# Layer 1 of a four-layer graph network: the sources' score parts are copied by ScalarE and added by VectorE instead of being added by identity products on TensorE

## What was changed

The four columns of score parts of each ring tile are no longer added on TensorE. In a new step function ScalarE waits until the group's tiles have landed, reads the four ring slots into registers, and copies 128 x 4 values for each item into a buffer of two chunks; it does so for each of the 112 groups, after it has made the turned one-hots of the group two steps on. VectorE, once in each chunk, adds the mask to the copied parts (128 x 128 values) and then adds the result to the destinations' parts in PSUM, where it had one such addition before. TensorE's score products are then a single product for each item, and TensorE no longer reads the ring's slots and no longer waits for the tiles to land.

```diff
--- before.py
+++ after.py
@@ -204,14 +204,15 @@
         w2 = late[:, 6 * D:8 * D].rearrange("p (n d) -> p n d", n=2)
         b1 = sb("b1", [P, 2])
         of_late = 8 * D
+        stg_flat = stg[:, :, :, :].rearrange("p b n d -> p (b n d)")
         exp_rows = score_w[:, of_late:of_late + 2 * CH * 8].rearrange("p (n i f) -> p n i f", n=2, f=8)
         sc, minus_d, starts_b, seg_max = (score_w[:, of_late + (4 + n) * P:of_late + (5 + n) * P] for n in range(4))
+        source_parts = stg_flat[:, 864:864 + 2 * P].rearrange("p (n i h) -> p n i h", n=2, h=H)
         smalls = of_late + 8 * P
         head_of, fore_aft = score_w[:, smalls:smalls + H], score_w[:, smalls + H:smalls + H + 2]
         drop = score_w[:, smalls + H + 2:smalls + H + 3]
         any_reset = score_w[:, smalls + H + 3:smalls + H + 4]
         pick_item = score_w[:, smalls + 8:smalls + 8 + CH]
-        stg_flat = stg[:, :, :, :].rearrange("p b n d -> p (b n d)")
         reset1, fwd, rev = stg_flat[:, 0:P + 1], stg_flat[:, 132:132 + P], stg_flat[:, 264:264 + P + 1]
         row_vals = stg_flat[:, 396:396 + 3 * CH]
         carries = stg_flat[0:H, 492:492 + 68]
@@ -321,6 +322,7 @@
         s_hot = sem("broadcast_onehot_steps")
         s_spread4 = sem("group_scores")
         s_prods = sem("group_rows_weighted")
+        s_parts = sem("source_parts_taken")
         s_tails = sem("group_tails_set")
         s_w2 = sem("layer2_weights_in")
         s_w3 = sem("layer3_weights_in")
@@ -743,6 +745,17 @@
                         if g % 2 == 1 and g // 2 + 2 < NG4 // 2:
                             broadcast_nodes(g // 2 + 2)
 
+                    def take_source_parts(g):
+                        at = group_values(mybir.EngineType.Activation, item_slots, g, 0, G, 0, RT1 - 1)
+                        tiles = act.value_load(item_slots[0:1, g, G:G + 1], min_val=1, max_val=NT)
+                        c = g * G // CH
+                        if c >= 2 and g % (CH // G) == 0:
+                            act.wait_ge(*visit(c - 2, 1))
+                        act.wait_ge(s_landed, tiles + NT)
+                        for k in range(G):
+                            ins = act.copy(source_parts[:, c % 2, (g * G + k) % CH, :], ring1[:, bass.ds(at[k] * W1C + D, H)])
+                        ins.then_inc(s_parts, 1)
+
                     def starts_for_turn(c):
                         if c:
                             act.wait_ge(*piece(c - 1, 1))
@@ -772,6 +785,8 @@
                             set_tails(step - LAG)
                         if step + 2 < NG4:
                             turned_onehots(step + 2)
+                        if step < NG4:
+                            take_source_parts(step)
                         if step % (CH // G) == CH // G - 1 and step // (CH // G) < NCH:
                             starts_for_turn(step // (CH // G))
                         if step >= LAG - 1 and (step - LAG + 1) % (CH // G) == 0 and (step - LAG + 1) // (CH // G) < NCH:
@@ -1100,16 +1115,12 @@
                     pe.wait_ge(s_xe, len(GROUPS))
 
                     def group_scores(g):
-                        at = group_values(mybir.EngineType.PE, item_slots, g, 0, G, 0, RT1 - 1)
                         j = node_tiles(mybir.EngineType.PE, tab1, g * G, NV)
-                        tiles = pe.value_load(item_slots[0:1, g, G:G + 1], min_val=1, max_val=NT)
                         if g % (CH // G) == 0 and g * G // CH >= 2:
                             pe.wait_ge(*visit(g * G // CH - 2, 1))
                         pe.wait_ge(s_hot, 2 * g + 2)
-                        pe.wait_ge(s_landed, tiles + NT)
                         for k in range(G):
-                            pe.matmul(score_at(g * G + k), onehT[:, g % SL, k, :], ad[:, bass.ds(j[k], 1), :].rearrange("p o h -> p (o h)"), start=True, stop=False)
-                            mm = pe.matmul(score_at(g * G + k), ident[:, :], ring1[:, bass.ds(at[k] * W1C + D, H)], start=False, stop=True)
+                            mm = pe.matmul(score_at(g * G + k), onehT[:, g % SL, k, :], ad[:, bass.ds(j[k], 1), :].rearrange("p o h -> p (o h)"), start=True, stop=True)
                         mm.then_inc(s_spread4, 1)
 
                     def turn_scores(c):
@@ -1647,9 +1658,12 @@
 
                     def clamp_scores(c):
                         i = c * CH
+                        dve.wait_ge(s_parts, (c + 1) * (CH // G))
+                        parts = source_parts[:, c % 2, :, :].rearrange("p i h -> p (i h)")
+                        ch.link(dve.tensor_tensor(parts.rearrange("p (i h) -> p i h", h=H), parts.rearrange("p (i h) -> p i h", h=H),
+                                                  tab1["ok"][:, i:i + CH].unsqueeze(2).to_broadcast([P, CH, H]), ALU.add))
                         dve.wait_ge(s_spread4, (c + 1) * (CH // G))
-                        ch.link(dve.tensor_tensor(sc.rearrange("p (i h) -> p i h", h=H), PS[:, 4 + c % 2, 0:P].rearrange("p (i h) -> p i h", h=H),
-                                                  tab1["ok"][:, i:i + CH].unsqueeze(2).to_broadcast([P, CH, H]), ALU.add))
+                        ch.link(dve.tensor_tensor(sc, PS[:, 4 + c % 2, 0:P], parts, ALU.add))
                         dve.scalar_tensor_tensor(sc, sc, 0.2, sc, ALU.mult, ALU.max).then_inc(s_scan, 1)
 
                     def scan_rows_alone(c):
```

## What the kernel has to compute

```python
def gat_conv(h, src, dst, W, att_src, att_dst, gat_b, n):
    xh = (h @ W).reshape(n, H, C)                       # H = 4, C = 32
    a_src = jnp.einsum('nhc,hc->nh', xh, att_src)
    a_dst = jnp.einsum('nhc,hc->nh', xh, att_dst)
    alpha = jax.nn.leaky_relu(a_src[src] + a_dst[dst], NEG_SLOPE)
    amax = jax.ops.segment_max(alpha, dst, num_segments=n)
    alpha = jnp.exp(alpha - amax[dst])
    denom = jax.ops.segment_sum(alpha, dst, num_segments=n)
    alpha = alpha / denom[dst]
    msg = xh[src] * alpha[:, :, None]
    out = jax.ops.segment_sum(msg, dst, num_segments=n)
    return out.reshape(n, H * C) + gat_b
```

## The kernel as it stood

| what | value |
|---|---|
| time, median of 3 runs | 3343.1 us (3335.89 to 3348.01) |
| the profiled execution: its own time, its span | 3341.91 us, 3339.8 us |
| busy share of the span: PE, PEld, DVE, ACT, POOL | 64%, 57%, 50%, 26%, 56% |
| layer 1 from 943 to 1225 us (282 us): PE, DVE, ACT, POOL busy | 271.96, 153.29, 77.84, 184.04 us |
| granted TensorE clock in that stretch | 0.50 |
| the same in layer 1 from 1225 to 1315 us (90 us), where no gather is left | 75.16, 61.98, 9.98, 0.00 us, clock 0.52 |
| the 416 gathers of layer 0 (L622) start from, to | 10.7, 533.4 us |

### One profiled run, no edit

How to read it: one execution, slowest core, us unless ns; L and a number is a source line. 1 busy time by engine, 2 the same in 40 slices (tenths; PEclk the granted TensorE clock), 3 DMA queues, 4 the chain that set the end, 5 groups by cost and what they waited for, 6 DMA issues and landing times.

```text
span 3339.8 us, 47432 instructions
## 1 busy us (share of the span) xinstructions
PE 2124.4 (64%) x10462; PEld 1894.7 (57%) x10463; DVE 1667.4 (50%) x4761; ACT 882.8 (26%) x2229; POOL 1856.8 (56%) x1913
## 2 busy tenths in 40 slices
PE   5554445599999995455777787736667544444452
PEld 3443335589999995324677777735556233333342
DVE  5665445345555557654444444465555633333335
ACT  2222222322222220211222222219993200000012
POOL 7777773477667720005777777715551067777730
PEclk6665556655555555787777777758888855555566
DMA  3221110433333310056556655525551222212200
GB/s 83 52 55 52 53 52 23 110 97 96 91 89 98 91 52 28 0 158 144 103 103 110 107 104 103 103 42 136 124 128 39 114 91 53 53 52 53 53 24 19
DMA packets 245209, 261.85 MB, mean 78 GB/s; under 512 B 36482, under 2 KB 197937, under 8 KB 245108
## 3 DMA queue, kind: packets, MB, share of 16 engines
q1 hardware_dynamic: 180260, 114.16, 15.4%
q0 software_dynamic: 56448, 116.57, 15.2%
q10 hardware_dynamic: 8400, 29.95, 2.7%
HBM read 194.89 MB, written 65.66 MB: 78 GB/s over the span
## 4 chain that ended last, share of the span: by engine, by line
PE 31%; POOL 29%; issue 16%; DVE 14%; DVEq 4%; DMA 4%; ACT 1%; SPq 0%; ACTq 0%; POOLq 0%
POOL gathered L622 22%; POOL gathered L603 6%; PE PS L1150 6%; PE PS L1112 5%; PE PS L970 5%; PE PS L1111 5%; DVE wide L1450 4%; PE PS L1212 2%; DMA gathered<-table,ix 2%; PE PS L1206 2%; PE PS L1190 1%; POOL pool_rows L635 1%; DVEq L404 1%; DVEq L1450 1%; PE PS L1200 1%
## 5 line engine op out<-in xcount | busy, mean ns | idle before, releaser
L940 PE MATMUL PS<-gathered,oneh 128*128 x1792 | 449.4, 430 | 552.0 <-SPq L489 220.0
L603 POOL DMA_INDIRECT gathered<-table,ix x516 | 489.0, 948 | 483.9 <-issue 473.5
L940 PEld LDWEIGHTS PS<-gathered,oneh 128*128 128x128 f32 x1792 | 387.0, 319 | 616.0 <-issue 615.9
L635 POOL DMA_INDIRECT pool_rows<-table,item_i x416 | 423.7, 1019 | 244.1 <-issue 120.8
L622 POOL DMA_INDIRECT gathered<-table,src_tiles x416 | 394.3, 948 | 294.6 <-SPq L463 168.1
L622 POOL DMA_INDIRECT gathered<-in_x_dram,item_i x416 | 397.2, 955 | 132.6 <-issue 125.3
L1450 DVE TENSOR_TENSOR pool_rows<-pool_rows,PS 128x128 f32 x448 | 128.4, 287 | 330.0 <-PE PS L940 281.8
L1111 PEld LDWEIGHTS PS<-wide,gathered 128*128 128x128 f32 x896 | 245.6, 333 | 33.5 <-issue 33.4
L1111 PE MATMUL PS<-wide,gathered 128*128 x896 | 240.8, 339 | 31.9 <-SPq L489 29.8
L1150 PE MATMUL PS<-gathered,oneh 128*128 128x136 f32 x896 | 242.5, 452 | 23.8 <-DVE gathered L1711 23.8
L1112 PE MATMUL PS<-pool_rows,ident 128*128 x896 | 254.2, 354 | 0.0
(11 more groups left out here) (376 smaller groups left out, 3484.6 us busy)
## 6 DMA issues: line engine op xcount, KB each, us to landing
spill<-gathered SPq DMA_DIRECT2D x132, 258.0 KB, 6.7
gathered<-spill SPq DMA_DIRECT2D x132, 258.0 KB, 3.2
gathered<-rel_rows ACTq DMA_DIRECT2D x56, 512.0 KB, 3.9
table<-wide SPq DMA_DIRECT2D x26, 512.0 KB, 2.6
gathered<-table,ix POOLq DMA_INDIRECT x516, 2.5
gathered<-in_x_dram,item_i POOLq DMA_INDIRECT x416, 2.5
pool_rows<-table,item_i POOLq DMA_INDIRECT x416, 2.6
table<-pool_rows SPq DMA_DIRECT2D x26, 256.0 KB, 3.0
```

Of the source, the lines that this page charges most:

```text
L603: pool.indirect_dma_start(ring[:, b, k, 0:width], None, table, bass.IndirectOffsetOnAxis(ap=ix[:, b, k:k + 1], axis=0)).then_inc(s_rows[b] ...
L635: pool.indirect_dma_start(ring1[:, q % RT1 * W1C:(q % RT1 + 1) * W1C], None, table1, bass.IndirectOffsetOnAxis(ap=src_tiles[:, q:q + 1], a ...
L940: mm = pe.matmul(sums_in(b, k, D), oneh[:, b, k, :], slots_flat[:, bass.ds(at[k] * D, D)], start=True, stop=True)
```

## Expected

TensorE was taken to bound layer 1, with GpSimd's gathers next. Of 192 us of products, the layer's end was to gain 100 us, less some 12 us for additions and late slots: 3255 us, range 3232 to 3295 us.

## Timing with the edit

The kernel now needs 2.8% less time.

| | before | after |
|---|---|---|
| time, median | 3342.9 us (4 runs, 3335.9 to 3348.0) | 3251.3 us (4 runs, 3246.8 to 3251.9) |
| ratio | 1 | 0.9724, 95% interval 0.9705 to 0.9744 |
| profiled execution, span | 3339.8 us | 3249.6 us |
| end of layer 1's steps | 1315 us | 1222.5 us |
| busy in the whole span: PE, PEld, ACT | 2124, 1895, 883 us | 1929, 1697, 934 us |

A forecast was written before the change was run, and what follows sets the result against it.

The forecast's parts named there:

- TensorE bounds the layer before: Layer 1 before the change: TensorE is the limit, busy for 272 of 282 us, with 29.1% of a chunk's chain on identity products.
- The products are worth 1.7 us a step, 13.7 us a chunk: Layer 1's identity products on TensorE: 0.43 us a pair, four pairs a step, 192 us over 112 groups.
- Not all of it can be had, because the gathers become the limit: Layer 1 after the change: GpSimd's gathers need 4.9 us a step, above TensorE's 4.2 us, so they set the pace.
- The sizes: Layer 1's end: last gather at about 1158 us, then about 55 us, so the end near 1213 us, 100 us earlier.
- The 12 us taken off: Deduction from layer 1's gain for the second addition in 14 chunks, 0.3 us each, and for slots that still come late.
- ScalarE stays near 3 us a step, below the gathers: ScalarE in layer 1: four copies at about 0.2 us each and something for addresses, beside 1.65 us a step.
- The way to a slower kernel that was named: ScalarE's copies cost 1.2 us or more each, its step becomes 6.5 us, kernel about 3400 us; slower given 0.03.

## Afterwards

### Why the prediction was right

The main cause: the change takes 448 identity products, 13.7 us a chunk of 32 items by the forecast, off TensorE, which was the limit of layer 1 with 272 of 282 us busy, and the layer then runs at the pace of GpSimd's gathers, 1.32 us each. With the products alone left out of the kernel before, it took 3250.7 us; with products of zeros put back into the changed kernel, 3342.1 us. The changed kernel takes 3251.3 us, the kernel before 3342.9 us. With 162 of its 416 gathers left out, the changed kernel took 3183.1 us, so the gathers hold it.

- **TensorE bounds the layer before.** Right. Leaving out 162 of the 416 gathers of layer 1 in the kernel before left its time where it was (3343.6 us, ratio 0.9997 with an interval of 0.9987 to 1.0006).
- **The products are worth 1.7 us a step, 13.7 us a chunk.** Right, and it can be measured where little else holds TensorE: a chunk takes 47.1 us before and 33.7 us in the changed kernel with 162 of its gathers left out, 13.4 us less.
- **Not all of it can be had, because the gathers become the limit.** Right, and this made the difference between a forecast of some 190 us and one of 88. A chunk of the changed kernel takes 40.4 us and not 33.7 us. With 162 of its gathers left out the changed kernel took 3183.1 us, 68 us less, and TensorE was busy for 94% of the middle of the layer again. This could be read before: subtract the gathers' waits for slots (42 us) from their 585 us, and 543 us remain that a faster TensorE was not expected to shorten; 549 us were measured.
- **The sizes.** The last gather was put at 1158 us and came at 1164.8 us, since a gather and its issue took 1.32 us instead of 1.30. From the last gather to the layer's end 55 us were reckoned, and it took 57.7 us, where it took 115 us before. So 35 us of the gain lie before the last gather and 57 us behind it, where TensorE no longer lags; together that is 92 us at the layer's end against the 100 us from which the forecast took 12 off. The last gather is a good mark for this sum but not the cause of what follows it: the chain of waits leaves the gathers already at 1138 us, 20 gathers earlier, and runs over products from there.
- **The 12 us taken off** were about right in sum and wrong in reason, and that is luck. The second addition in each chunk was to cost 0.3 us each on the path, and slots were to come late. The products left out alone, without any copy or second addition, gave the same time within 0.6 us, and the waits for slots were 1.2 us. What filled their place were the 7 us of slower gathers and the 3 us of a longer end. Without the 12 us the forecast would have been 3243 us, 8 us from the measured time instead of 4.
- **ScalarE stays near 3 us a step, below the gathers.** Right: the four copies take 0.53 us a step where 0.8 us was reckoned, but they bring more than their busy time. In the changed kernel with 162 gathers left out, where ScalarE seldom waits for rows, it is idle for 0.94 us before the four copies with no releaser in the profile; the reads of the addresses, for which the prediction allowed "something", stand there, but that they are the cause is argued and not shown. With 1.65 us of other work that makes 3.1 us a step. In the changed kernel itself ScalarE's waits of 126 us from 943 to 1165 us end with a landing. The way to a slower kernel that was named, 1.2 us or more for each copy with its address reads and waits, did not come: about 1.5 us for all four.

A rival that the diff invites is that the gain comes from TensorE no longer waiting for tiles to land or reading slots into registers. Both are still there in the kernel before with the products alone left out, which has the full gain (3250.7 us). Both are gone in the changed kernel with products of zeros put back, which has no gain (3342.1 us). So they were worth nothing measurable.

What is not settled is why some gathers take longer, up to 2.8 us where the median is 0.95 us, and what the 0.30 us between two gathers are. No run varied either.

### What to carry to other kernels

Work taken off the engine that is the limit is worth its time only down to the pace of the next one, and here that pace could be read in the trace before the change: take the next engine's stretch from first to last instruction and subtract its waits for the limiting engine. What remained was 543 us, and 549 us were measured. What the limiting engine still did after the next one's last instruction has to be counted as well; here 57 of the 92 us came from there. TensorE's busy time in layer 1 fell by 185 us (639.6 to 454.2 us), and the kernel gained 92 us. With another engine as the limit, extra work on engines with room did not show in the time: without the 448 copies and 14 additions the kernel took 3250.7 us, with them 3251.3 us.

A small addition done as a product with the identity pays for a product and a weight load of its own. In this kernel four columns of score parts took 0.43 us on TensorE, where a product of 136 columns took 0.53 us (2.11 us for four). As a copy on ScalarE they took 0.13 us busy, or some 0.37 us with the idle time before the copies. So the copy is not much cheaper than the product; what counted is that ScalarE had room and TensorE had none.

### What the runs showed of the hardware that was not expected

Four independent copies of 128 x 4 values in a row take ScalarE 0.52 us, though each lasts 193 ns by itself: they overlap, so the price of one more in a row is about 0.11 us (0.52 less 0.19, over three). The reckoning had used 0.2 us each.

TensorE's granted clock did not answer to the lighter load: it was 0.50, the level of 1.2 GHz, in the middle of layer 1 with 96% of the time busy (before), with 81% (after the change) and with 94% (the changed kernel with 162 gathers left out).
